# A decoder layer on eight cores: both attentions in one block, two norms from one variance, two GpSimd scalings with two operations

## The chip, the cores and the metric

The kernel runs on the 8 cores of one Trainium2 chip. Each core takes one of the 8 sequences (256 tokens of 512 features) and all weights. The metric is the device time in microseconds (us) of the slowest core; the time shown is the median of 3 runs. A profiled execution is longer than its span, which goes from the first to the last instruction of the slowest core.

## The reference

Three sublayers follow each other, and behind each the sum with the residual is normalised (layer norm without weights, epsilon 1e-5):

```python
x = _layernorm(x + _L0_attn_ref(x, cond, Wq, bq, Wkv, ...))       # 16 heads of 32, 256 keys, 8 bit rounding of q, k, v, p
x = _layernorm(x + _L0_xattn_ref(x, ctx_2048, ln_w, ln_b, ...))   # begins with _ln(x): (x - mu) * rsqrt(var + 1e-5) * w + b
x = _layernorm(x + _L0_ffn_ref(x, ln1_w, ln2_w, ...))             # begins with x * rsqrt(mean(x * x) + 1e-6) * w
```

The second sublayer has a self attention over the tokens and a cross attention over the 256 rows of ctx_2048 (8 groups of 2 heads of 128 each). Its inputs to the projections are divided by scales, clamped and rounded to fp8; its two attentions are concatenated, rounded to fp8 again and projected. The third is a gated feed-forward part of 2048 features, its gate modulated by a small causal attention.

So at both places between sublayers two norms follow one another: a layer norm, and then either another layer norm (before the second sublayer) or a root-mean-square norm (before the third).

## The kernel before

The kernel is written by engine: each stage (`first_attention` with names s1, in the profile `s_`; `second_attention`, `at_`; `feed_forward`, `ff_`) opens a block and writes for each engine the list of its instructions, with semaphores between them. The order on an engine is the order in which the lines are called. At the end of a stage all engines meet in a barrier, and its semaphores are cleared (`Mem.release`, L88 to L93). Tokens stand in 2 tiles of 128 rows. Tiles named `sh_` live through all stages: `x1` (the residual of the second sublayer), `x2` (that of the third, at first the input rows, then the transposed context), `xn` (normalised rows that TensorE transposes), the ring `raw` of 8 slots for weights as they are loaded, and `w_q`, `w_kv`, their high and low parts for two units of 4 slices.

Weights come through one queue of SyncE: a slot is loaded (`W.load`, L184), ScalarE makes the high part (`split_high`, L245) or scales the raw weights in place (`scale_raw`, L206), and VectorE or GpSimd makes the low part (`split_low`, L266 and L267). For two of the slices GpSimd scales itself (`split_low_scaled`, L256) and then subtracts (L258). In the first attention GpSimd scales the output weights in the same way (L441), casts them (L443) and subtracts (L445).

The end of the first attention: TensorE's last projection gives the sum with the residual (`add_residual`, L880); `moments(0, t)` takes statistics, aggregate and variance plus epsilon (L885 to L889); GpSimd takes the power -1/2 (L454); `normalise(0, t)` writes x1 (L893); `moments(1, t)` and `normalise(1, t)` do the same on x1 and write xn. Meanwhile ScalarE splits slices 4 to 7 and scales two slices of raw weights.

The start of the second attention: TensorE transposes xn (L1105); ScalarE scales and shifts it for each of four kinds (`scale_x`, L1281); VectorE rounds each of the first six halves in three instructions (`quantise_x`: L107, L112, L116, called roundings below), two for each kind; TensorE projects (L1120, L1142) when two halves are there, GpSimd in the meantime splits slices 4 to 7. Ahead of the roundings VectorE has a prelude (L1582 to L1588): small constants and the low parts of slice 3.

The end of the second attention: `sum_rows` (L1648 to L1655) makes the sum and its variance, `normalise_rows` (L1659) writes x2 and then its squares with their sum (`squares`, L1688); GpSimd scales, adds epsilon and takes the power (`power`, L1698, L1700); `M.normalise` (L1704) writes xn. ScalarE splits the first slices of the feed-forward weights (L245) as soon as the last projection is done. Behind the barrier TensorE transposes xn (L1861).

## Time and profile before

| | us |
|---|---|
| median of 3 runs (453.02 to 455.57) | 455.23 |
| the profiled execution | 453.66 |
| its span, slowest core (2 of 0 to 7; the others 446.9 to 450.6) | 451.9 |

| engine, core 2 | busy us | share of the span |
|---|---|---|
| TensorE (PE) | 372.5 | 82% |
| VectorE (DVE) | 340.9 | 75% |
| ScalarE (ACT) | 266.1 | 59% |
| GpSimd (POOL) | 178.0 | 39% |

The first attention takes up to about 104 us, the second up to about 325, the feed-forward part the rest. The mean granted clock of TensorE on core 2 is 0.894 of full speed. A timeline row gives the start, the time from the start of the first to the end of the last instruction that it merges, the engine, the line, the operation, the tiles (output <- inputs), their shape and the count; in square brackets stand the idle time of the engine just before and what ended it. PEq or POOLq L93 there is the barrier.

### The profile page before, as it was taken

The page shows a single profiled execution, that of the slowest core. Times are in us where ns is not written, and L with a number is a line of the kernel's source. Part 1 is how long each engine was busy: PE and PEld are TensorE (multiplying, and loading weights), DVE is VectorE, ACT ScalarE, POOL GpSimd, SP SyncE. Part 2 cuts the span into 40 slices and gives each one's busy share as a digit, 9 for nine tenths or more (in the row PEclk, how much of TensorE's full clock was granted, in tenths as well). Part 3 has the DMA queues.
Part 4 walks back from the last instruction along what each step waited for, and adds up shares of the span by engine and source line. Part 5 has one row for each costly group of instructions (what it writes and reads, how often), then busy time and mean ns, then how long its engine had stood idle before and what let it go on. Part 6 is the DMA issues. An engine that isn't in the chain of part 4 may idle for free. (4 is left out here: it accounts for less than half of the span.)

```text
span 451.9 us, 6915 instructions; the slowest of 8 cores (446.9 to 451.9 us)
## 1 busy us (share of the span) xinstructions
PE 372.5 (82%) x2216; PEld 303.3 (67%) x2216; DVE 340.9 (75%) x835; ACT 266.1 (59%) x616; POOL 178.0 (39%) x205
## 2 busy tenths in 40 slices
PE   4848579921867889899999999899388899899993
PEld 2446358811646767777777777667287898899982
DVE  0795988787968999888787879888756776665652
ACT  1325578565564568778668676785413774775710
POOL 1450780226586235454454423532451000015861
PEclk9988655675887899999999999999769999999998
DMA  8950520053463243243333426336271032083001
GB/s 194 303 180 7 184 81 15 7 181 69 166 186 132 83 159 102 87 146 118 108 96 94 105 82 185 97 99 224 97 220 48 3 94 94 4 272 102 1 1 46
DMA packets 22099, 50.52 MB, mean 112 GB/s; under 512 B 3664, under 2 KB 5248, under 8 KB 22016
## 3 DMA queue, kind: packets, MB, share of 16 engines
q1 hardware_dynamic: 22064, 50.08, 35.7%
q8 instruction: 18, 0.29, 0.3%
q14 instruction: 17, 0.14, 0.1%
HBM read 49.50 MB, written 0.52 MB: 111 GB/s over the span
## 5 line engine op out<-in xcount | busy, mean ns | idle before, releaser
L267 POOL TENSOR_TENSOR sh_w_kv<-sh_raw,sh_w_kv 128x512 fp32r<-128x512 f32 (+1 forms) x48 | 64.0, 1349 | 21.8 <-ACT sh_w_kv L245 21.6
L1120 PE MATMUL at_pq_ps<-sh_w_q,at_xq 128*128 128x512 f32 x128 | 36.2, 430 | 9.2 <-DVE at_xq L116 6.4
L1320 ACT ACTIVATE at_e<-at_s_ps,at_nmax 128x256 f32<-128x256 f32 x64 | 29.6, 484 | 17.3 <-DVE at_nmax L1541 17.3
L1120 PEld LDWEIGHTS at_pq_ps<-sh_w_q,at_xq 128*128 128x128 f32 x128 | 25.0, 205 | 14.8 <-DVE at_xq L116 6.8
L1831 POOL TENSOR_TENSOR ff_att<-sh_xn,ff_att 128x512 fp32r<-128x512 f32 x4 | 5.5, 1378 | 66.7 <-ACT ff_att L2108 66.7
L1193 PE MATMUL at_s_ps<-at_k_f,at_q_f 128*128 128x256 f32 x128 | 30.3, 380 | 1.2 <-ACT at_e L1320 1.2
L1193 PEld LDWEIGHTS at_s_ps<-at_k_f,at_q_f 128*128 128x128 f32 x128 | 24.1, 190 | 10.8 <-issue 8.2
L1221 PE MATMUL at_o_ps<-at_pT,at_v_f 128*128 128x512 f32 x64 | 30.1, 593 | 0.0
L1142 PE MATMUL at_pkv_ps<-sh_w_kv,at_xq 128*128 128x256 f32 x128 | 20.6, 323 | 11.3 <-DVE at_kn L1532 11.2
L1142 PEld LDWEIGHTS at_pkv_ps<-sh_w_kv,at_xq 128*128 128x128 f32 x128 | 18.9, 225 | 14.7 <-DVE at_kn L1532 14.3
L267 DVE TENSOR_TENSOR sh_w_q<-sh_raw,sh_w_q 128x512 fp32r<-128x512 f32 x24 | 26.3, 1116 | 2.7 <-ACT sh_w_q L245 2.7
L245 ACT ACTIVATE sh_w_q<-sh_raw,sh_w_scale 128x512 fp32r<-128x512 f32 x30 | 21.8, 731 | 9.6 <-DVE at_lnq L1605 5.9
L245 ACT CAST sh_w_kv<-sh_raw 128x512 fp32r<-128x512 f32 x40 | 25.0, 631 | 0.0
L1520 DVE TENSOR_SCALAR at_qn<-at_pq_ps,at_q_mv,at_q_rs 128x128 f32<-128x128 f32 x64 | 21.6, 399 | 2.2 <-POOL at_q_rs L1413 2.2
L1556 DVE TENSOR_SCALAR at_e<-at_e,at_rden 128x256 f32<-128x256 f32 x64 | 22.0, 406 | 0.6
L1409 POOL TENSOR_SCALAR at_q_ve<-at_q_mv 128x4 f32<-128x4 f32 x16 | 3.5, 220 | 44.9 <-DVE at_q_mv L1496 44.8
L1541 DVE TENSOR_REDUCE at_nmax<-at_s_ps 128x4 f32<-128x1024 f32 x16 | 19.5, 1218 | 1.9 <-PE at_s_ps L1193 1.9
L668 ACT ACTIVATE s_e_f<-s_s_ps,s_nmax,s_q_s 128x256 f32<-128x256 f32 x32 | 17.8, 564 | 5.2 <-DVE s_nmax L857 5.1
L1237 PE MATMUL at_pq_ps<-sh_w_q,at_xq 128*128 128x512 f32 x64 | 20.6, 404 | 0.0
L1147 PE MATMUL at_pkv_ps<-sh_w_kv,at_c_hi 128*128 128x512 f32 x64 | 20.3, 398 | 0.2 <-DVE at_kn L1532 0.2
L1237 PE MATMUL at_pq_ps<-sh_w_kv,at_xq 128*128 128x512 f32 x64 | 19.8, 391 | 0.0
L1330 ACT COPY at_pT<-at_pT_ps 128x1024 f32<-128x1024 f32 x16 | 16.5, 1028 | 5.3 <-PE at_pT_ps L1210 5.3
(311 smaller groups left out, 1096.9 us busy)
## 6 DMA issues: line engine op xcount, KB each, us to landing
sh_raw<-in_w_self SPq DMA_DIRECT2D x16, 512.0 KB, 7.5
sh_raw<-in_w_cross SPq DMA_DIRECT2D x16, 512.0 KB, 3.6
sh_raw<-in_wproj SPq DMA_DIRECT2D x16, 512.0 KB, 3.8
sh_raw<-in_w_gu SPq DMA_DIRECT2D x16, 512.0 KB, 3.7
sh_raw<-in_w_down SPq DMA_DIRECT2D x8, 512.0 KB, 5.5
sh_raw<-in_wqk SPq DMA_DIRECT2D x4, 512.0 KB, 4.2
sh_raw<-in_wkv SPq DMA_DIRECT2D x4, 256.0 KB, 6.5
sh_raw<-in_wq SPq DMA_DIRECT2D x4, 256.0 KB, 7.7
```

The source lines that it names most:

```text
L245: last = nc.scalar.mul(hi, src, scale) if scale is not None else nc.scalar.copy(hi, src)
L267: if scale is not None else ops.tensor_tensor(lo, src, f32(hi), ALU.subtract))
L1120: last = nc.tensor.matmul(pq_ps[j][:, :], xq8[:, 3 * kind, k, j * P:(j + 1) * P], w[:, d % 2, k, :], start=(k == 0 and y == 0), stop=(k == ...
L1142: last = nc.tensor.matmul(pkv_ps[:, cut], xq8[:, 1 + i, k, tok], w[:, d % 2, k, cut], start=(k == 0 and y == 0), stop=(k == KB - 1 and y = ...
L1147: last = nc.tensor.matmul(pkv_ps[:, :], c[:, k, tok], w[:, d % 2, k, :], start=(k == 0 and y == 0), stop=(k == KB - 1 and y == 2))
L1193: last = nc.tensor.matmul(s_ps[:, i, :], q_f[:, d % 2, u, i * P:(i + 1) * P], k_f[:, d % 2, keys], start=True, stop=True)
L1221: last = nc.tensor.matmul(o_ps[:, :, :].rearrange("p h t -> p (h t)"), v_f[:, d % NV, kt, cols], pT[:, kt, :, :].rearrange("p i c -> p (i ...
L1237: last = nc.tensor.matmul(pq_ps[j][:, :], cat_q[:, s % RING, h * SEQ + j * P:h * SEQ + (j + 1) * P], w[:, par, k, :], start=(s == 0 and h ...
L1320: last = nc.scalar.activation(e[u][:, i, :], s_ps[:, i, :], ACT.Exp, bias=nmax[u][:, i:i + 1], accum_out=den[u][:, i:i + 1])
L1520: last = nc.vector.tensor_scalar(qn[d % 2][:, j, c], pq_ps[j][:, c], q_mv[:, j, h, 0:1], q_rs[:, j, h:h + 1], ALU.subtract, ALU.mult)
L1541: nc.vector.tensor_reduce(nmax[u][:, :], s_ps[:, :, :], axis=AX.X, op=ALU.max, negate=True).then_inc(max_ready, 1)
L1556: last = nc.vector.tensor_scalar(e[u][:, i, :], e[u][:, i, :], rden[u][:, i:i + 1], None, ALU.mult)
```

## The change

Both attentions stand in one block. Their semaphores are collected in one list and cleared once, ahead of the feed-forward part; the first attention hands over three of them, which count tiles: xn is written, x1 is written, the residual is summed. SyncE waits for the last before it loads the small tables, the context (over the input rows) and further weights; TensorE and GpSimd wait for xn.

The two norms at each place come from one variance v: the first has the factor (v + 1e-5)^-1/2, and the second of the normalised rows, whose variance is v / (v + 1e-5), leads to (v (1 + eps) + 1e-5 eps)^-1/2 for both norms together, with eps = 1e-5 for the layer norm and 1e-6 for the root-mean-square norm. VectorE writes both sums beside each other, GpSimd takes both powers in one instruction, and VectorE writes first xn and then x1 or x2. The two scalings on GpSimd are written as a multiplication by the scale and one by 1.0, where they had one operation. Many semaphores that VectorE alone raised and waited for are replaced by one that counts.

```diff
-            nc.gpsimd.tensor_scalar(src, src, scale, None, ALU.mult).then_inc(self.scaled, 1)
+            nc.gpsimd.tensor_scalar(src, src, scale, 1.0, ALU.mult, ALU.mult).then_inc(self.scaled, 1)
...
-                nc.gpsimd.tensor_scalar(wp[:, f, :], wp[:, f, :], v_fs[:, f:f + 1], None, ALU.mult).then_inc(wp_scaled, 1)
+                nc.gpsimd.tensor_scalar(wp[:, f, :], wp[:, f, :], v_fs[:, f:f + 1], 1.0, ALU.mult, ALU.mult).then_inc(wp_scaled, 1)
...
+            def moments(t):
+
+                dve.wait_ge(y_sum, t + 1)
+                own(nc.vector.bn_stats(st[:, t, :], x1[:, t, :]))
+                own.settle()
+                own(nc.vector.bn_aggr(mv[:, t, :], st[:, t, :]))
+                own.settle()
+                nc.vector.tensor_scalar(ve[:, t, 0:1], mv[:, t, 1:2], 1.0 + EPS, EPS * EPS, ALU.mult, ALU.add).then_inc(ve_ready, 1)
+                nc.vector.tensor_scalar(ve[:, t, 1:2], mv[:, t, 1:2], EPS, None, ALU.add).then_inc(ve_ready, 1)
...
             add_residual(0)
-            moments(0, 0)
+            moments(0)
             W.split_low(dve, nc.vector, 2, 0)
             normalise(0, 0)
             add_residual(1)
-            moments(0, 1)
-            moments(1, 0)
+            moments(1)
+            W.split_low(dve, nc.vector, 2, 1)
             normalise(0, 1)
-            moments(1, 1)
             normalise(1, 0)
-            W.split_low(dve, nc.vector, 2, 1)
             normalise(1, 1)
+        return xn_ready, x1_ready, y_sum
...
         def _(sp):
+            sp.wait_ge(y_sum, TILES)
...
             def transpose_x():
+                pe.wait_ge(xn_ready, J)
...
+            pool.wait_ge(xn_ready, J)
             nc.gpsimd.memset(half[:, :], -0.5).then_inc(half_ready, 1)
...
-            M.set_half(pool)
             for j in range(J):
-                pool.wait_ge(o_ve_ready, j + 1)
-                nc.gpsimd.tensor_tensor(x_rs[:, j:j + 1], x_ve[:, j:j + 1], half[:, 0:1], ALU.pow).then_inc(o_rs_ready, 1)
-                M.power(pool, j)
+                pool.wait_ge(o_ve_ready, 2 * j + 2)
+                nc.gpsimd.tensor_tensor(x_rs[:, j, :], x_ve[:, j, :], half[:, 0:2], ALU.pow).then_inc(o_rs_ready, 1)
...
             sum_rows(0)
             third_attention_low(2, (0,))
-            normalise_rows(0)
+            normalise_for_feed_forward(0)
             sum_rows(1)
-            M.normalise(dve, 0)
             third_attention_low(2, (1,))
-            normalise_rows(1)
-            M.normalise(dve, 1)
+            normalise_for_feed_forward(1)
+            for j in range(J):
+                normalise_rows(j)
...
-        first_attention(nc, A, x1, W, folded, ident, x2, M.xn, affine)
-        second_attention(nc, A, W, M, ident, x1, x2, affine)
+        sems = []
+        with nc.Block() as block:
+            left = first_attention(nc, block, sems, A, x1, W, folded, ident, x2, M.xn, affine)
+            second_attention(nc, block, sems, left, A, W, M, ident, x1, x2, affine)
+        nc.clear_and_free_semaphores(sems)
+        nc.all_engine_barrier()
         feed_forward(nc, A, W, M, ident, folded, x1, x2, out, out_done)
```

The order of instructions shows what moves at the first seam. This is VectorE before, from the variance of tile 0 for the second norm (s_ve) over both second norms to the start of the second attention (at_tiny). A row has the line, the operation, the output and inputs, and the semaphores waited for (after the barrier those reuse the numbers of the first stage, and show its names):

```order
L889 TENSOR_SCALAR s_ve<-s_mv 128x1 [waits s1_mv_ready1]
L893 TENSOR_SCALAR sh_x<-sh_x,s_mv,s_rstd 128x512 [waits s1_rstd_ready0]
L885 BN_STATS s_st<-sh_x 128x6 [waits s1_normed0]
L887 BN_AGGR s_mv<-s_st 128x2 [waits s1_stats_ready1]
L889 TENSOR_SCALAR s_ve<-s_mv 128x1 [waits s1_mv_ready1]
L893 TENSOR_SCALAR sh_xn<-sh_x,s_mv,s_rstd 128x512 [waits s1_rstd_ready1]
L266 SCALAR_TENSOR_TENSOR sh_w_kv<-sh_raw,sh_w_scale,sh_w_kv 128x256 [waits sh_w_kv_hi_ready]
L266 SCALAR_TENSOR_TENSOR sh_w_kv<-sh_raw,sh_w_scale,sh_w_kv 128x256
L893 TENSOR_SCALAR sh_xn<-sh_x,s_mv,s_rstd 128x512 [waits s1_rstd_ready1]
L283 UNCONDITIONAL_BRANCH
L1473 UNCONDITIONAL_BRANCH [waits barrier_Pool_Activation_PE_DVE_SP_release]
L1582 MEMSET at_tiny 128x2
```

And VectorE now, from the only variance of tile 1, in its two forms:

```order
L884 TENSOR_SCALAR s_ve<-s_mv 128x1 [waits s1_own_line]
L885 TENSOR_SCALAR s_ve<-s_mv 128x1
L267 SCALAR_TENSOR_TENSOR sh_w_kv<-sh_raw,sh_w_scale,sh_w_kv 128x256 [waits sh_w_kv_hi_ready]
L267 SCALAR_TENSOR_TENSOR sh_w_kv<-sh_raw,sh_w_scale,sh_w_kv 128x256
L891 TENSOR_SCALAR sh_xn<-sh_x,s_mv,s_rstd 128x512 [waits s1_rstd_ready]
L891 TENSOR_SCALAR sh_x<-sh_x,s_mv,s_rstd 128x512 [waits s1_xn_ready,s1_rstd_ready] x2
L1469 UNCONDITIONAL_BRANCH
L1578 MEMSET at_tiny 128x2
```

The statistics of the second norm are gone, the split of w_kv stands ahead of the last norms, xn comes before x1, and only a branch, without a barrier, lies between the stages.

ScalarE at the same seam, before: the last high parts, the two scalings of raw weights, the barrier, the scaling of the transposed rows (at_cat).

```order
L245 ACTIVATE sh_w_kv<-sh_raw,sh_w_scale 128x256 [waits sh_raw_in7]
L245 ACTIVATE sh_w_kv<-sh_raw,sh_w_scale 128x256
L206 ACTIVATE sh_raw<-sh_raw,sh_w_scale 128x512 x2
L283 UNCONDITIONAL_BRANCH
L1272 UNCONDITIONAL_BRANCH [waits barrier_Pool_Activation_PE_DVE_SP_release]
L1281 ACTIVATE at_cat<-at_s_ps,sh_a_b,sh_a_w 128x256 [waits s1_wq_in0]
```

And ScalarE now:

```order
L246 ACTIVATE sh_w_kv<-sh_raw,sh_w_scale 128x256 [waits sh_raw_in7]
L246 ACTIVATE sh_w_kv<-sh_raw,sh_w_scale 128x256
L207 ACTIVATE sh_raw<-sh_raw,sh_w_scale 128x512 x2
L1269 UNCONDITIONAL_BRANCH
L1278 ACTIVATE at_cat<-at_s_ps,sh_a_b,sh_a_w 128x256 [waits at_xT_done]
```

The order of its work is the same; the barrier is gone, and the first scaling waits for the transposes alone.

VectorE at the second seam, before, from the sum of tile 1 (sh_x with at_scale) to the barrier:

```order
L1648 SCALAR_TENSOR_TENSOR sh_x<-at_pq_ps,at_scale,sh_x 128x512 [waits s1_mx_ready]
L1651 BN_STATS at_x_st<-sh_x 128x6 [waits s1_rounded]
L1653 BN_AGGR at_x_mv<-at_x_st 128x2 [waits s1_pT_done]
L1655 TENSOR_SCALAR at_x_ve<-at_x_mv 128x1 [waits s1_pT_ready]
L1704 TENSOR_SCALAR sh_xn<-sh_x,sh_rstd 128x512 [waits sh_rstd_ready]
L266 SCALAR_TENSOR_TENSOR sh_w_kv<-sh_raw,sh_w_ln,sh_w_kv 128x512 [waits sh_w_kv_hi_ready]
L1659 TENSOR_SCALAR sh_x<-sh_x,at_x_mv,at_x_rs 128x512 [waits s1_rden_ready]
L1688 SCALAR_TENSOR_TENSOR sh_xn,sh_ms<-sh_x 128x512 [waits s1_o_ready]
L1704 TENSOR_SCALAR sh_xn<-sh_x,sh_rstd 128x512 [waits sh_rstd_ready]
L1026 UNCONDITIONAL_BRANCH
L2166 UNCONDITIONAL_BRANCH [waits barrier_Pool_Activation_PE_DVE_SP_release]
```

And now, from the same sum:

```order
L1646 SCALAR_TENSOR_TENSOR sh_x<-at_pq_ps,at_scale,sh_x 128x512 [waits at_projected]
L1648 BN_STATS at_x_st<-sh_x 128x6 [waits at_own_line]
L1650 BN_AGGR at_x_mv<-at_x_st 128x2 [waits at_own_line]
L1652 TENSOR_SCALAR at_x_ve<-at_x_mv 128x1 [waits at_own_line]
L1654 TENSOR_SCALAR at_x_ve<-at_x_mv 128x1
L267 SCALAR_TENSOR_TENSOR sh_w_kv<-sh_raw,sh_w_ln,sh_w_kv 128x512 [waits sh_w_kv_hi_ready]
L1658 TENSOR_SCALAR sh_xn<-sh_x,at_x_mv,at_x_rs 128x512 [waits at_o_rs_ready]
L1663 TENSOR_SCALAR sh_x<-sh_x,at_x_mv,at_x_rs 128x512 [waits sh_normed] x2
L2288 UNCONDITIONAL_BRANCH
L2147 UNCONDITIONAL_BRANCH [waits barrier_Pool_Activation_PE_DVE_SP_release]
```

The squares and the normalisation by the root mean square are gone, both powers are waited for at once, and the two writes of x2 stand last ahead of the barrier.

## Rows read from the trace of the kernel before

**Rows 1.** Engine time by stretch: busy us (instructions), granted clock (PEclk), DMA share, GB/s

```profile
108.00:113.00 5.00, 0.01 (x1) 0.02 (x1) 4.79 (x9) 2.60 (x7) 4.72 (x4) 0.50 0.68 155
...
118.00:123.00 5.00, 3.14 (x20) 2.46 (x20) 4.62 (x24) 3.10 (x8) 2.86 (x5) 1.00 0.00 0
...
128.00:133.00 5.00, 2.81 (x17) 2.13 (x15) 3.09 (x16) 5.00 (x10) 3.70 (x5) 1.00 0.60 201
...
140.00:150.00 10.00, 6.70 (x40) 5.77 (x39) 7.92 (x27) 6.14 (x12) 4.77 (x6) 0.97 0.44 143
...
240.00:260.00 20.00, 19.77 (x97) 15.19 (x96) 17.22 (x59) 14.47 (x37) 10.03 (x14) 1.00 0.32 89
```

**Rows 2.** Timeline of TensorE at the first seam

```profile
112.98 5.68 PE L1120 MATMUL at_pq_ps<-sh_w_q,at_xq 128*128 128x512 f32 x16 [6.38 <-DVE at_xq L116]
...
118.73 2.15 PE L1142 MATMUL at_pkv_ps<-sh_w_kv,at_xq 128*128 128x256 f32 x16
```

**Rows 3.** Timeline of VectorE at the first seam

```profile
96.29 0.15 DVE L889 TENSOR_SCALAR s_ve<-s_mv 128x1 f32<-128x1 f32 x1
...
100.19 0.54 DVE L893 TENSOR_SCALAR sh_xn<-sh_x,s_mv,s_rstd 128x512 f32<-128x512 f32 x1
...
104.69 0.06 DVE L1582 MEMSET at_tiny<- 128x2 f32 x1 [3.95 <-PEq L93]
...
108.63 0.66 DVE L107 TENSOR_SCALAR at_cat<-at_cat 128x512 f16<-128x512 bf16 x1
...
110.29 1.34 DVE L107 TENSOR_SCALAR at_cat<-at_cat 128x512 f16<-128x512 bf16 x1
...
116.39 0.29 DVE L107 TENSOR_SCALAR at_cat<-at_cat 128x512 f16<-128x512 bf16 x1
...
118.50 0.88 DVE L1492 BATCH_NORM_STATS2 at_q_st<-at_pq_ps 128x6 f32<-128x128 f32 x4
```

**Rows 4.** Timeline of GpSimd at the first seam

```profile
105.58 2.79 POOL L267 TENSOR_TENSOR sh_w_q<-sh_raw,sh_w_q 128x512 fp32r<-128x512 f32 x2 [0.85 <-DVE sh_w_q L266]
...
108.46 1.62 POOL L256 TENSOR_SCALAR sh_raw<-sh_raw,sh_w_scale 128x512 f32<-128x512 f32 x1
...
110.17 1.31 POOL L258 TENSOR_TENSOR sh_w_q<-sh_raw,sh_w_q 128x512 fp32r<-128x512 f32 x1
...
113.48 1.27 POOL L258 TENSOR_TENSOR sh_w_q<-sh_raw,sh_w_q 128x512 fp32r<-128x512 f32 x1
```

**Rows 5.** Timeline of ScalarE at the first seam

```profile
102.03 1.32 ACT L206 ACTIVATE sh_raw<-sh_raw,sh_w_scale 128x512 f32<-128x512 f32 x2
...
105.78 3.76 ACT L1281 ACTIVATE at_cat<-at_s_ps,sh_a_b,sh_a_w 128x256 bf16<-128x256 f32 x8 [2.43 <-PE at_s_ps L1105]
```

**Rows 6.** Timelines of TensorE, VectorE and ScalarE at the second seam

```profile
318.36 0.61 PE L1237 MATMUL at_pq_ps<-sh_w_kv,at_xq 128*128 128x512 f32 x2
...
326.22 1.09 PE L1861 MATMUL ff_f_ps<-sh_ident,sh_xn 128*128 128x128 f32 x4 [7.25 <-PEq L93]
...
319.58 0.75 DVE L1648 SCALAR_TENSOR_TENSOR sh_x<-at_pq_ps,at_scale,sh_x 128x512 f32<-128x512 f32 x1
...
321.31 0.15 DVE L1655 TENSOR_SCALAR at_x_ve<-at_x_mv 128x1 f32<-128x1 f32 x1
...
324.65 0.49 DVE L1704 TENSOR_SCALAR sh_xn<-sh_x,sh_rstd 128x512 f32<-128x512 f32 x1 [0.94 <-POOL sh_rstd L1700]
...
323.31 0.71 ACT L245 ACTIVATE sh_w_kv<-sh_raw,sh_w_ln 128x512 fp32r<-128x512 f32 x1
```

**Rows 7.** GpSimd by line and form: busy us, mean ns, idle before and what ended it

```profile
L441 POOL TENSOR_SCALAR sh_raw<-sh_raw,s_v_fs 128x512 f32<-128x512 f32 x4 | 8.2, 2057 | 16.7 <-DVE s_v_fs L800 16.7
...
L443 POOL CAST sh_w_kv<-sh_raw 128x512 fp32r<-128x512 f32 x4 | 2.8, 694 | 0.3
```

**Rows 8.** Timeline of VectorE in the softmax loop of the first attention

```profile
49.83 1.27 DVE L857 TENSOR_TENSOR s_nmax<-s_mx,s_q_s 128x2 f32<-128x2 f32 x1
...
52.67 0.16 DVE L857 TENSOR_TENSOR s_nmax<-s_mx,s_q_s 128x2 f32<-128x2 f32 x1
```

More of the change, by code:

```diff
@@ L355, in first_attention @@
         q_proj, q_read, q_int, qT_done, qT_ready = (m.sem(n) for n in ("q_proj", "q_read", "q_int", "qT_done", "qT_ready"))
-        scored, mx_ready, nmax_ready, exped, rounded = (
-            m.sem(n) for n in ("scored", "mx_ready", "nmax_ready", "exped", "rounded"))
-        pT_done, pT_ready, pv_done, rden_ready = (m.sem(n) for n in ("pT_done", "pT_ready", "pv_done", "rden_ready"))
+        scored, nmax_ready, exped, rounded = (m.sem(n) for n in ("scored", "nmax_ready", "exped", "rounded"))
+        pT_done, pT_ready, pv_done = (m.sem(n) for n in ("pT_done", "pT_ready", "pv_done"))
         o_ready, oT_done, oT_hi_ready, oT_ready, out_proj = (
@@ L361, in first_attention @@
         x_added, y_sum = m.sem("x_added"), m.sem("y_sum")
-        stats_ready, mv_ready, ve_ready, rstd_ready, normed = ([m.sem(f"{n}{i}") for i in range(2)] for n in (
-            "stats_ready", "mv_ready", "ve_ready", "rstd_ready", "normed"))
-        cols_in, rsc_ready, cols_ready, f_last = (m.sem(n) for n in ("cols_in", "rsc_ready", "cols_ready", "f_last"))
-        shifted = m.sem("shifted")
+        ve_ready, rstd_ready, xn_ready, x1_ready, own_line = (
+            m.sem(n) for n in ("ve_ready", "rstd_ready", "xn_ready", "x1_ready", "own_line"))
+        cols_in, cols_ready = m.sem("cols_in"), m.sem("cols_ready")
         a_in, wo_in, wv_in, oa_zero, oa_done, oa_ready, vm_done, f_scaled, f_high, f_split = (
@@ L460, in _ @@
                 split_folded(KB + i, vm_w, vm_f, i)
-            for i in range(2):
-                for t in range(TILES):
-                    inverse_deviation(i, t)
+            for t in range(TILES):
+                inverse_deviations(t)
         @block.tensor
@@ L900, in scale_columns @@
-                dve.wait_ge(rsc_ready, 1)
-                shift_line(nc.vector.tensor_scalar(rsc[:, :, :], rsc[:, :, :], FP8_SHIFT, None, ALU.mult))
-                shift_line.settle()
+                own(nc.vector.reciprocal(rsc[:, :, :], cols[:, 2:6, :]))
+                own.settle()
+                own(nc.vector.tensor_scalar(rsc[:, :, :], rsc[:, :, :], FP8_SHIFT, None, ALU.mult))
+                own.settle()
                 for i, a in enumerate(affine):
@@ L1492, in stats_q @@
                     last = nc.vector.bn_stats(q_st[:, j, h, :], pq_ps[j][:, h * HD2:(h + 1) * HD2])
-                last.then_inc(q_stats[j], 1)
-                dve.wait_ge(q_stats[j], d + 1)
+                own(last)
+                own.settle()
                 for h in range(4):
@@ L1506, in stats_k @@
                     last = nc.vector.bn_stats(k_st[:, j, u, :], pkv_ps[:, u * HD2:(u + 1) * HD2])
-                last.then_inc(k_stats, 1)
-                dve.wait_ge(k_stats, t + 1)
+                own(last)
+                own.settle()
                 for u in range(GP):
@@ L1547, in invert @@
                 dve.wait_ge(exped, v + 1)
-                nc.vector.reciprocal(rden[u][:, :], den[u][:, :]).then_inc(rden_ready, 1)
+                own(nc.vector.reciprocal(rden[u][:, :], den[u][:, :]))
             def normalise_p(d, u):
@@ L1552, in normalise_p @@
                     return
-                v = GP * d + u
-                dve.wait_ge(rden_ready, v + 1)
+                own.settle()
                 for i in range(4):
@@ L1580, in quantise @@
                 fp8_widen(nc, cat_q[:, v % RING, :], y, back[:, 0:1]).then_inc(cat_quantised, 1)
+            own = Line(dve, own_line)
             line(nc.vector.memset(tiny[:, :], 2.0 ** -24))
@@ L1637, in _ @@
             dve.wait_ge(sc_in, 16)
-            nc.vector.tensor_tensor(scale[:, :], sc[:, 0:1], sc[:, 1:2], ALU.mult).then_inc(scale_ready, 1)
-            dve.wait_ge(scale_ready, 1)
+            own(nc.vector.tensor_tensor(scale[:, :], sc[:, 0:1], sc[:, 1:2], ALU.mult))
+            own.settle()
             for v in LAST_VISITS:
```

127 lines of the change are left out of this document (53 added, 74 removed).

## The prediction

> **What bounds the kernel now.** First the table of engine time by stretch [rows 1]: from 240 us on in the second attention TensorE is busy 19.77 of 20 us at the full granted clock of 1.00, so nothing there can be won by what this change touches. The stretches to look at are the two seams, where TensorE stands still: 108 to 113 us has 0.01 us of its work, and the first transposes of the feed-forward part at 326.22 waited 7.25 us [rows 6]. Then the timelines of each engine around the first seam. TensorE starts the projections of the second attention at 112.98 us [rows 2], and the row says for what it waited 6.38 us: the rounded rows (at_xq) that VectorE makes. VectorE left the first attention at 100.19 + 0.54 = 100.73 us and entered the second at 104.69 [rows 3]; GpSimd entered at 105.58 [rows 4]. ScalarE came last to the barrier: its two scalings of raw weights start at 102.03 and last 1.32, so 103.35 us, and its next work, the scaling of the transposed rows, starts at 105.78 [rows 5]. So the first barrier is held by ScalarE's weight splits, not by the norms. At the second seam VectorE is last: its final normalisation ends at 324.65 + 0.49 = 325.14 us, ScalarE ends at 323.31 + 0.71 = 324.02 [rows 6].
>
> **The first seam.** Three steps on VectorE (statistics, aggregate, addition) and a power on GpSimd go for each of the two tiles, and so do barrier and semaphore clearing. The normalised rows for TensorE now come from the first variance. VectorE has that of tile 1 at 96.29 + 0.15 = 96.44 us [rows 3], one more small addition follows, then two weight splits stand ahead of the waiting normalisation, so I put the second tile's end near 98.2 us, and the transposes right behind. This wins nothing by itself: late next is ScalarE, whose weight splits are in its program ahead of the rows' scaling, until 103.35. The scaling of the rows starts there instead of at 105.78, 2.43 earlier; its eight instructions take 3.76 together, so the first pair is ready 0.94 later, near 104.3.
>
> VectorE gains more than ScalarE. Before, its prelude (constants and three weight splits) stood behind the barrier, from 104.69 to 108.63, and the first rounding waited for it [rows 3]. Now the prelude can run from about 99.3 and, at its old 3.94 us, ends by 103.3, under ScalarE's work. The first rounding starts at 104.3 instead of 108.63: 4.3 us earlier.
>
> Some of that is given back, because GpSimd's splits now lie under the roundings and not under the prelude. A rounding (three instructions) takes 1.05 us in the clear: 116.39 to 118.50 holds two. The six took 108.63 to 118.50 = 9.87 us, so 9.87 - 6.30 = 3.57 us were lost, all while GpSimd worked, until 113.48 + 1.27 = 114.75 [rows 3, 4]: 3.57 lost in 6.12 us, 0.58 of each. GpSimd needs ScalarE's first raw scaling, at 102.03 + 0.66 = 102.7, and its 105.58 to 114.75 = 9.17 us of work then end at 111.9, or at 110.0 if the two scalings are as short as I take them below. Overlap 7.6 or 5.7 us, loss 4.4 or 3.3, end of the six at 104.3 + 6.3 + 4.4 = 115.0 or 113.9, a gain of 3.5 or 4.6. TensorE starts after the second rounding: 2.1 / 0.42 = 5.0 us after 104.3, so 109.3 instead of 112.98, and its sixteen matmuls and the key projection behind them (118.73 [rows 2]) come 3.7 earlier. The later of both decides: **3.6 us** saved, with 2.4 (ScalarE's shift alone) and 4.6 as its ends.
>
> One row, and then a rule. A rounding step that met a GpSimd subtraction took 1.34 us instead of 0.29, as long as the subtraction's 1.31; the step of 0.66 at 108.63 ended while GpSimd's scaling of 1.62 us still ran [rows 3, 4]. The Trainium skill (SBUF — State Buffer, "Who interferes with whom") says that VectorE in a two-port mode and GpSimd lock each other out for the whole instruction. The first row agrees, the second does not, so I take the measured loss. By the rule alone the gain nearly goes; that is the first rival below.
>
> The waits that are added: SyncE waits for the last residual sum (VectorE, before 96.3 us [rows 3]); behind it stand five small loads, the context and the weights of unit 2, which so far stood behind the barrier (104.69) and now come some 8 us earlier. Nobody needs them before step 1 of the second attention, behind the six roundings. They are hidden while the weights ScalarE splits up to 103.35 land ahead of them on the one queue; each us that those come later costs one us of the 3.6. GpSimd waits for the normalised rows near 98.2, and what is queued behind needs ScalarE's 102.7 anyway: nothing. TensorE's new wait has only its transposes behind it. Shared semaphores in place of single ones wait for the same instruction on the same engine: nothing.
>
> **The second seam.** The squares, two small powers, two small scalings and the separate root-mean-square normalisations go; two small additions come. TensorE's last projection matmuls end at 318.36 + 0.61 = 318.97 [rows 6]. VectorE took 319.58 to 321.31 + 0.15 = 1.88 us from the sum to the variance; it now begins when the matmuls end, so 320.85, one more small addition 320.9. The power costs 0.94 at most (the wait ahead of the normalisation at 324.65, which held a scaling too), with a weight split under it, and three normalisations follow at 0.49: about 323.4. Then ScalarE is last at 324.02, a time set by the same matmuls, and the barrier opens 325.14 - 324.02 = **1.1 us** earlier. Ends: nothing, if a longer clearing of both stages' semaphores takes it all, and 1.7, VectorE's own shift.
>
> **The two GpSimd scalings.** The wide form with two multiplications is in no row. Bounds: 0.69 us, the cast of the same shape, and 2.06 us, the mean of the old form in the first attention [rows 7]. I take 0.8, near the cast, which like the scaling reads one tile. That frees GpSimd for 4 x 1.25 = 5 us between 47 and 64 us, where it is waited for by nobody near; it sat idle 16.7 us before. What counts is VectorE beside it: a product of two tiny operands took 1.27 us where GpSimd subtracted (49.83) and 0.16 where it didn't (52.67) [rows 8]. Four subtractions remain, in other places: one more such meeting costs 1.1, two fewer give 2.2. I take **0.3 us** saved.
>
> **Sum.** 3.6 + 1.1 + 0.3 = 5.0 us. The profiled execution took 453.66 us (451.9 span and 1.76 around it), so it would take 448.7. The median of the runs, 455.23, lies 1.57 above that execution; the same 5.0 off it gives 450.2 us. I carry the shift to the end whole, since behind each seam the next work waits for engines, not for transfers.
>
> **Rivals.**
> A. The lock. Each GpSimd instruction stops the roundings for all its length: 104.3 + 6.3 + 7.6 = 118.2 instead of 118.5, only 0.3 is left of the first seam. With 1.1 and 0.3: 453.5 us. For it: the 1.34 us row. Against it: the 0.66 us row.
> B. More falls out. Roundings 4.6, second seam 1.7, softmax loop 2.2: 8.5, so 446.7 us. For it: VectorE has hardly any idle time from 108 to 113 us (4.79 of 5 [rows 1]). Against it: TensorE's start, 3.7 earlier at most by the measured loss.
> C. Slower, by the clock. Granted TensorE clock behind the first seam goes between its two levels: 0.50 (1.2 GHz) in 108 to 113 us after the long idle, 1.00 (2.4 GHz) in 118 to 123 [rows 1]. The Trainium skill (TensorE: Matmul & The Clock Gate, "Part 1: The HAM clock gate") names the low level as that of an idle array; the trace agrees. If, with the gaps in other places, the low level held on through the start of the second attention, the busy time at the high level in three stretches there, 3.14 + 2.81 + 6.70 = 12.65 us [rows 1], would double. Idle TensorE time in those 20 us, 7.35, can absorb some: 5.3 to 12.65 lost, 9.0 in the middle, 459.2 us. It decides against the change from 5.0 us on. Against it: the order of work and the idle lengths change little.
> D. The change does less than it says: the barrier goes, but the prelude isn't hidden, because VectorE's tail of four normalisations and the prelude run past 104.3. Then 2.4 + 1.1: 451.7 us.
>
> **Chances.** Forecast, 448 to 452.5 with D in it: 0.60. B: 0.18. A: 0.17, half of it beyond 0.5% faster. C: 0.05. A difference under 0.5% (2.3 us) can't be told from none here; that is 452.95 to 457.5. Faster 0.60 + 0.18 + 0.07 = 0.85, same 0.10, slower 0.05. The range that leaves 2 in 10 out goes from 446.2 (gain 9.0) to 453.9 (gain 1.3).
>
> **What would show it.** In the new profile: ScalarE's raw scalings end near 103.3 and the rows' scaling follows with no gap; VectorE's prelude ends before that; the first rounding starts near 104.3 and the projections near 109.3; the wide GpSimd scaling takes near 0.8 us; the second seam's first transposes come 7.25 - 1.1 = 6.1 us after the last projection matmul, with ScalarE ending last ahead of the barrier. Wrong would be: ScalarE kept waiting for its weights past 103.3, the six roundings over 11 us long, or the gain at 125 us gone again by 240.

## The result, and the profile after

The changed kernel takes **449.47 us** in the median against 455.14 for the kernel before, run in the same series: a ratio of 0.9891 (95% interval 0.9869 to 0.9914), some 5 us less. The ratio compares only runs in which no die had a lower clock and longer spans than the other (one run of each kernel, 469.52 and 486.54 us, is left out), so it is not quite the quotient of the medians. The forecast was 450.2 (446.2 to 453.9). The profiled execution takes 448.7 us, its span on the slowest core (4) is 446.5, and the busy times there are TensorE 366.6, VectorE 336.3, ScalarE 266.0 and GpSimd 169.6 us.

The time is that of the slowest of eight cores, and the cores differ by some 2 us from run to run. A second number is steadier: the mean span of all cores over the same runs. It is 449.1 us before and 444.8 after (4.3 less; the standard error of such a mean is 0.1 to 0.5 for the kernels below). The 449.1 is taken from the four series of the experiments, which ran on three chips; in each the kernel before ran too, with means of 448.8 to 449.3. The kernel after was timed in its own series alone, so a difference from it of up to some 0.5 us is not told from none.

The first seam after, core 4, ScalarE's timeline (start, us, engine, line, operation, tiles, count, idle before). It answers [rows 5]:

```profile
97.06 0.72 ACT L246 ACTIVATE sh_w_q<-sh_raw,sh_w_scale 128x512 fp32r<-128x512 f32 x1 [0.56 <-DMA sh_raw<-in_w_self]
97.69 3.29 ACT L246 ACTIVATE sh_w_kv<-sh_raw,sh_w_scale 128x256 fp32r<-128x256 f32 x8
100.88 1.32 ACT L207 ACTIVATE sh_raw<-sh_raw,sh_w_scale 128x512 f32<-128x512 f32 x2
102.11 3.71 ACT L1278 ACTIVATE at_cat<-at_s_ps,sh_a_b,sh_a_w 128x256 bf16<-128x256 f32 x8
```

The gap of 2.43 us between the raw scalings and the rows' scaling is gone. The splits still wait for their weights (0.56 us for a DMA in the first row). VectorE and GpSimd at the same place, the answers to [rows 3, 4]:

```profile
100.00 0.17 DVE L1584 TENSOR_SCALAR at_back<-at_tiny_h 128x2 f32<-128x2 f16 x1
103.20 1.19 DVE L108 TENSOR_SCALAR at_cat<-at_cat 128x512 f16<-128x512 bf16 x1 [3.03 <-ACT at_cat L1278]
104.42 0.76 DVE L113 TENSOR_SCALAR at_cat<-at_cat 128x512 uint16<-128x512 uint16 x1
105.22 1.45 DVE L117 TENSOR_SCALAR at_xq<-at_cat,at_back 128x512 fp32r<-128x512 f16 x1
106.59 0.28 DVE L108 TENSOR_SCALAR at_cat<-at_cat 128x512 f16<-128x512 bf16 x1
106.90 0.59 DVE L113 TENSOR_SCALAR at_cat<-at_cat 128x512 uint16<-128x512 uint16 x1
107.52 1.45 DVE L117 TENSOR_SCALAR at_xq<-at_cat,at_back 128x512 fp32r<-128x512 f16 x1
108.89 0.28 DVE L108 TENSOR_SCALAR at_cat<-at_cat 128x512 f16<-128x512 bf16 x1
...
113.10 0.89 DVE L1488 BATCH_NORM_STATS2 at_q_st<-at_pq_ps 128x6 f32<-128x128 f32 x4
114.02 0.38 DVE L1492 BATCH_NORM_AGGREGATE at_q_mv<-at_q_st 128x2 f32<-128x6 f32 x4
115.37 0.89 DVE L1488 BATCH_NORM_STATS2 at_q_st<-at_pq_ps 128x6 f32<-128x128 f32 x4 [0.97 <-PE at_pq_ps L1117]
```

```profile
101.76 2.48 POOL L268 TENSOR_TENSOR sh_w_q<-sh_raw,sh_w_q 128x512 fp32r<-128x512 f32 x2 [4.08 <-ACT sh_raw L207]
104.34 0.70 POOL L257 TENSOR_SCALAR sh_raw<-sh_raw,sh_w_scale 128x512 f32<-128x512 f32 x1
105.12 1.26 POOL L259 TENSOR_TENSOR sh_w_q<-sh_raw,sh_w_q 128x512 fp32r<-128x512 f32 x1
106.48 0.86 POOL L257 TENSOR_SCALAR sh_raw<-sh_raw,sh_w_scale 128x512 f32<-128x512 f32 x1
107.43 1.26 POOL L259 TENSOR_TENSOR sh_w_q<-sh_raw,sh_w_q 128x512 fp32r<-128x512 f32 x1
```

VectorE's prelude ends at 100.17, 3.03 us before it is needed. The first rounding starts right when ScalarE's first pair is there. Each long step (1.19, 0.76, 1.45, 0.59, 1.45) lies under a GpSimd instruction and ends 0.15 to 0.3 us behind it; the four roundings after 108.69 take 1.05 each. TensorE's first seam, and the second seam on three engines, to set beside [rows 2, 6]:

```profile
109.03 6.30 PE L1117 MATMUL at_pq_ps<-sh_w_q,at_xq 128*128 128x512 f32 x16 [9.49 <-DVE at_xq L117]
115.17 2.08 PE L1139 MATMUL at_pkv_ps<-sh_w_kv,at_xq 128*128 128x256 f32 x16
...
320.83 1.09 PE L1842 MATMUL ff_f_ps<-sh_ident,sh_xn 128*128 128x128 f32 x4 [6.60 <-PEq L2292]
```

```profile
318.57 0.71 ACT L246 ACTIVATE sh_w_kv<-sh_raw,sh_w_ln 128x512 fp32r<-128x512 f32 x1
```

```profile
317.48 0.55 DVE L1658 TENSOR_SCALAR sh_xn<-sh_x,at_x_mv,at_x_rs 128x512 f32<-128x512 f32 x1 [0.59 <-POOL at_x_rs L1467]
317.95 0.99 DVE L1663 TENSOR_SCALAR sh_x<-sh_x,at_x_mv,at_x_rs 128x512 f32<-128x512 f32 x2
```

The transposes now wait 6.60 us instead of 7.25 (L2292 is the barrier). ScalarE ends last at 319.28, VectorE at 318.94, and the transposes start 1.55 us behind ScalarE. Before, they started 1.08 behind the last engine, VectorE.

**One table for all runs.** Weights land on each core at another moment, so one core of one execution tells little. All numbers but the first column are means over the eight cores of the profiled execution, each read from such timelines. *Later of two*: the moment from which the queries' second statistics can run, which is the later of two means over the cores: the six roundings' end, read as the start of the first statistics, plus these (0.89 + 0.38 = 1.27 us, V for VectorE), and the end of the sixteen query matmuls, read as the start of the key projection (T for TensorE). *Behind ScalarE*: the same, counted from the end of its two raw scalings, where their place is unchanged. *Rest*: from the later of two to the last projection matmul of the second attention. *Seam 2*: from there to the first transposes.

| kernel | mean span | later of two | behind ScalarE | rest | seam 2 |
|---|---|---|---|---|---|
| before | 449.1 | 116.63 V | 16.42 | 199.2 | 7.25 |
| after | 444.8 | 113.41 T | 13.16 | 199.0 | 6.60 |
| e1 one operation | 445.6 | 113.27 V | 13.08 | 198.9 | 6.60 |
| e2 barrier | 447.9 | 115.53 T | 15.51 | 199.1 | 6.60 |
| e3 clear late | 444.9 | 111.75 T | 12.53 | 199.1 | 6.07 |
| e4 hold | 445.7 | 114.13 V | 13.46 | 198.9 | 6.60 |
| e5 raw first | 444.3 | 112.54 T | | 199.0 | 6.60 |
| e6 rows first | 444.1 | 112.57 T | | 199.0 | 6.61 |
| e7 constants | 442.9 | 111.67 T | | 197.8 | 6.62 |
| e8 seam 2 | 445.9 | 113.26 T | 13.00 | 199.3 | 5.38 |
| e9 all | 442.5 | 112.47 T | | 197.8 | 5.40 |
| e10 seam 2, later | 444.0 | 112.97 T | 12.76 | 199.3 | 5.38 |
| e11 norms apart | 445.0 | 113.69 T | 14.56 | 199.0 | 6.61 |
| e12 all again | 442.6 | 113.34 T | | 197.8 | 5.40 |

The rest is 198.9 to 199.3 us in every kernel that leaves the step behind alone. So, to within these 0.4 us, the first seam is worth what moves the later of two. Before to after that is 116.63 - 113.41 = 3.2 us; the last projection matmul comes 315.82 - 312.39 = 3.4 earlier. With 0.65 at the second seam and 0.2 in the feed-forward part that makes some 4.2, so the 4.3 of the mean span is accounted for.

### The profile page after: what moved, and what is told of

Same layout as the page of the kernel before. It is cut to its first block and busy times, and to the rows that moved or that the text cites. A ratio compares the mean times of both kernels' runs of the same rounds, so it can differ in the third digit from the quotient of the medians.

```text
span 446.5 us, 6878 instructions; the slowest of 8 cores (442.7 to 446.5 us)
## 1 busy us (share of the span) xinstructions
PE 366.6 (82%) x2214; PEld 298.8 (67%) x2216; DVE 336.3 (75%) x829; ACT 266.0 (60%) x616; POOL 169.6 (38%) x198
## 5 line engine op out<-in xcount | busy, mean ns | idle before, releaser
L1288 ACT COPY at_v_f<-at_pkv_ps 128x256 f32<-128x256 f32 x16 | 6.0, 374 | 26.2 <-PE at_o_ps L1218 13.2
```

## The experiments

The theory: ScalarE's weight splits set the start of the second attention, the missing barrier lets its rows' scaling and VectorE's prelude run on, and GpSimd beside the roundings takes part of it back. The rivals: the shorter GpSimd scalings carry the gain, or the fused norms do.

**e1, both GpSimd scalings with one operation again.**

```diff
-            nc.gpsimd.tensor_scalar(src, src, scale, 1.0, ALU.mult, ALU.mult).then_inc(self.scaled, 1)
+            nc.gpsimd.tensor_scalar(src, src, scale, None, ALU.mult).then_inc(self.scaled, 1)
...
```

> The kernel after, with both GpSimd scalings as one multiplication again. Main theory (ScalarE's weight splits held the first barrier, and the missing barrier is what saves): the two wide scalings of the first seam go from 0.70 and 0.86 us back to some 1.6 each, 1.7 us more GpSimd work, at 0.58 us of VectorE time for each us beside it 1.0 us on the first seam; nothing in the softmax loop. Some 450.4 us against 449.5, ratio to before 0.991. Rival (the shorter scalings carry the gain): 453 us or more, ratio 0.995 to 1.

450.92 us, ratio 0.9908 (0.9875 to 0.9942), mean span 0.7 more with 0.45 of error: the rival, with a ratio of 0.995 or more, falls. Behind ScalarE the first seam ends 0.1 us earlier, where 1.0 later was expected. Core 4, GpSimd and VectorE:

```profile
105.40 1.81 POOL L257 TENSOR_SCALAR sh_raw<-sh_raw,sh_w_scale 128x512 f32<-128x512 f32 x1
107.30 1.26 POOL L259 TENSOR_TENSOR sh_w_q<-sh_raw,sh_w_q 128x512 fp32r<-128x512 f32 x1
```

```profile
105.48 0.75 DVE L113 TENSOR_SCALAR at_cat<-at_cat 128x512 uint16<-128x512 uint16 x1
106.27 0.48 DVE L117 TENSOR_SCALAR at_xq<-at_cat,at_back 128x512 fp32r<-128x512 f16 x1
106.67 0.69 DVE L108 TENSOR_SCALAR at_cat<-at_cat 128x512 f16<-128x512 bf16 x1
107.39 1.31 DVE L113 TENSOR_SCALAR at_cat<-at_cat 128x512 uint16<-128x512 uint16 x1
```

Two steps end while the long scaling still runs and a third 0.15 us behind it, together 0.86 us longer than in the clear (1.92 against 0.29 + 0.49 + 0.28); one waits out the whole subtraction (1.31 against 0.29). The short scaling in the kernel after cost 0.47 (0.76 against 0.29). With the long form the six roundings end 0.7 us later behind ScalarE, but the subtractions come later too, the first two roundings suffer less and TensorE starts 0.6 earlier. Both ways the later of two is the same.

**e2, a barrier between the attentions again, without clearing.**

```diff
         with nc.Block() as block:
             left = first_attention(nc, block, sems, A, x1, W, folded, ident, x2, M.xn, affine)
+        with nc.Block() as block:
             second_attention(nc, block, sems, left, A, W, M, ident, x1, x2, affine)
```

> The kernel after, with two blocks, so a barrier between the attentions again, though without a clearing of semaphores there; norms and scalings stay as after. Main theory: the rows' scaling starts about 1.1 us behind ScalarE's last raw scaling, VectorE's prelude stands behind the barrier again (1.3 to 3.9 us ahead of the first rounding), so the first seam loses 2 to 3.5 of what it gained; the second seam keeps its 0.65: 451.8 to 453 us, ratio 0.993 to 0.995. Rival (the fused norms or the shorter scalings carry the gain): 450 us or less, ratio 0.989 to 0.990.

452.56 us, ratio 0.9957 (0.9938 to 0.9975): 3.1 of the 4.3 us of mean span are gone with the barrier alone, though norms and scalings are those of after. Behind ScalarE the seam takes 15.51 instead of 13.16. Core 4, ScalarE and VectorE:

```profile
99.28 1.32 ACT L207 ACTIVATE sh_raw<-sh_raw,sh_w_scale 128x512 f32<-128x512 f32 x2
102.38 3.76 ACT L1278 ACTIVATE at_cat<-at_s_ps,sh_a_b,sh_a_w 128x256 bf16<-128x256 f32 x8 [1.78 <-PE at_s_ps L1102]
```

```profile
101.28 0.06 DVE L1578 MEMSET at_tiny<- 128x2 f32 x1 [3.02 <-PEq L2288]
...
105.02 0.17 DVE L1584 TENSOR_SCALAR at_back<-at_tiny_h 128x2 f32<-128x2 f16 x1
105.22 0.68 DVE L108 TENSOR_SCALAR at_cat<-at_cat 128x512 f16<-128x512 bf16 x1
```

The rows' scaling starts 1.78 behind ScalarE's end (1.1 was expected; 2.43 with the clearing before), and the prelude stands behind the barrier again and ends 0.03 ahead of the first rounding. This shows the missing barrier as the cause of most of the gain.

**e3, the first attention's semaphores cleared at the very end.**

```diff
-        sems = []
+        sems, early = [], []
...
-            left = first_attention(nc, block, sems, A, x1, W, folded, ident, x2, M.xn, affine)
+            left = first_attention(nc, block, early, A, x1, W, folded, ident, x2, M.xn, affine)
...
+        nc.clear_and_free_semaphores(early)
+        nc.all_engine_barrier()
```

> The kernel after, but the first attention's semaphores are cleared at the very end, so that the second seam clears only the second attention's, as before. In the kernel after the first feed-forward transposes start 1.55 us behind ScalarE's end on all cores; in the one before, 1.08 behind VectorE's end. Theory 'clearing': the 1.55 falls to 1.1 to 1.3. Rival 'ScalarE as the last to arrive costs more': it stays at 1.55. The time is within 0.5 us of the kernel after either way, with up to 0.5 added at the end.

449.67 us, ratio 0.9889 (0.9863 to 0.9915). Core 4, ScalarE's end (316.60 + 0.70 = 317.30) and TensorE:

```profile
316.60 0.70 ACT L246 ACTIVATE sh_w_kv<-sh_raw,sh_w_ln 128x512 fp32r<-128x512 f32 x1
```

```profile
318.33 1.08 PE L1842 MATMUL ff_f_ps<-sh_ident,sh_xn 128*128 128x128 f32 x4 [6.07 <-PEq L2292]
```

The gap behind ScalarE falls from 1.55 to 1.03 us (1.1 to 1.3 expected) and the seam from 6.60 to 6.07, on all cores. Clearing both stages' semaphores at once costs 0.5 us there; that ScalarE is the last to arrive costs nothing. The time is the same, the clearing only moved.

**e4, GpSimd held until the second rounding.**

```diff
             pool.wait_ge(W.q_ready, KB)
+            pool.wait_ge(x_quantised, 2)
             for s in range(KB, 2 * KB):
```

> The kernel after, with GpSimd's four weight splits of the first seam held until the second rounding is done. Theory (GpSimd beside the roundings makes them slow): the first two roundings take 2.1 us instead of 5.7 on the slowest core, the projections start 3 to 3.5 us earlier, and the loss moves to roundings three to six (4.2 us become 6 to 8), so that the statistics of the queries start at the earliest 1 us sooner: 448.5 to 449.5 us, ratio 0.987 to 0.989. Rival (the roundings are slow for another reason, such as ScalarE's scaling of the next rows beside them): the first two still take over 4 us and the projections start less than 1.5 us earlier.

450.98 us, ratio 0.9918 (0.9889 to 0.9946), above the 448.5 to 449.5 that were expected. The first two roundings take 2.2 us instead of 5.6, and TensorE starts 3.8 us earlier behind ScalarE, so GpSimd made them slow. Yet the attention ends 0.25 us later behind ScalarE: the same loss falls on roundings three to six, VectorE becomes the later of two (13.46 instead of 13.16), and TensorE's earlier start is worth nothing.

**e5, e6, e7: what stands ahead of the first rounding, and a wait behind.** e5 moves ScalarE's raw scalings ahead of its eight small splits; e6 moves these splits behind the scaling of the first four row halves too; e7 also makes the affine constants on GpSimd and moves VectorE's two steps on the smoothing factors one normalisation later. Each has the edits of the one before; the cuts show what is new.

```diff
+            for s in range(KB, KB + 2):
+                W.scale_raw(act, s, 0)
             act.wait_ge(out_proj, TILES)
             for s in range(KB, 2 * KB):
                 W.split_high(act, s, 1)
-            for s in range(KB, KB + 2):
-                W.scale_raw(act, s, 0)
```

```diff
-            for s in range(KB, 2 * KB):
-                W.split_high(act, s, 1)
...
             for i in range(HALVES):
+                if i == XRING:
+                    for s in range(KB, 2 * KB):
+                        W.split_high(act, s, 1)
                 scale_x(i)
```

```diff
...
-            for i, f in enumerate((SCALE, SCALE, 1.0, 1.0)):
-                nc.vector.tensor_scalar(lnq[:, :, i], lnc[:, :, i], f, None, ALU.mult).then_inc(consts_ready, 1)
...
+            pool.wait_ge(lnc_in, 64)
+            for i, f in enumerate((SCALE, SCALE, 1.0, 1.0)):
+                nc.gpsimd.tensor_scalar(lnq[:, :, i], lnc[:, :, i], f, 1.0, ALU.mult, ALU.mult).then_inc(lnq_ready, 1)
...
```

> The kernel after, with ScalarE's two raw scalings moved ahead of its eight small key and value splits, so that GpSimd can start its weight splits some 2.8 us sooner on the slow cores, while VectorE still waits for rows. Theory (all GpSimd work beside the six roundings costs 0.58 us per us, wherever it falls): the first two roundings take about 3.4 us instead of 5.7 and the six end 1.5 us sooner; since the projections too start 2 us sooner, the end of the attention follows by 1.3 to 1.5: 448 to 448.5 us, ratio 0.984 to 0.986. Rival (the held start of GpSimd showed it: the last projection stays 212.1 to 212.4 us behind ScalarE, whatever the roundings do): no change, 449.5 us.

> As the run with the raw scalings first, and the small key and value splits moved behind ScalarE's scaling of the first four transposed rows. Theory (behind the missing barrier the first rounding waits for ScalarE's splits alone): on cores whose weights land late the first rounding starts 2 to 2.7 us sooner, as soon as the transposes and VectorE's prelude allow; with GpSimd's work beside it the six end about 3 us sooner than in the kernel after, and the time is 446.5 to 447.5 us, ratio 0.981 to 0.984. Rival (VectorE's prelude, now beside GpSimd, takes ScalarE's place): the first rounding is at most 1 us sooner and the time 448 to 449.5.

> As the run with the rows first, and the four small multiplications that make the query and key affine constants moved from VectorE, where ScalarE waits 5 us for them, to GpSimd's idle time, the two steps on the smoothing factors one normalisation later. Theory (VectorE's queue is what step 1 of the second attention waits for): 1.5 us sooner from there on, 445 to 446 us, ratio 0.978 to 0.981. Rival (step 1 waits for TensorE and GpSimd's powers, not for VectorE): no change against the run with the rows first.

e5 448.29 (0.9891, 0.9858 to 0.9923), e6 447.97 (0.9880, 0.9842 to 0.9919), e7 446.22 us (0.9864, 0.9807 to 0.9921). In mean span e5 wins 0.6, not 1.3, and e6 0.8, not 2 to 3 (0.4 and 0.6 if each is taken from the kernel before of its own series). The rival of e6 holds. GpSimd's splits now lie beside VectorE's prelude, which ends at 101.7 in e6 in the mean of the cores instead of 99.6 and holds the first rounding: 101.7 in both kernels. e7 wins 1.2 more (1.5 expected), and the rest is 1.2 shorter (197.8 instead of 199.0): there VectorE's queue was waited for, as expected.

**e8 and e10, a shorter second seam.** Both move ScalarE's last eight splits behind the second barrier, and VectorE's two last normalisations to one place (e8) or another (e10) of the feed-forward part.

```diff
-            for s in range(QK_UNIT * KB, (GU_UNIT + 1) * KB):
+            for s in range(QK_UNIT * KB, GU_UNIT * KB):
...
-            for j in range(J):
-                normalise_rows(j)
...
             keep_high(1)
+            weights_high(GU_UNIT, range(KB))
...
```

> The kernel after, with ScalarE's last eight weight splits and VectorE's two last normalisations moved from ahead of the second barrier into idle time behind it. Theory (ScalarE's splits, ending 5.05 us behind the last projection, hold that barrier): the first transposes come 5.3 to 5.5 us behind the last projection instead of 6.60, the feed-forward part takes as long as before, and the time is 448.2 to 448.6 us, ratio 0.985 to 0.987. Rival (the moved work comes late for the feed-forward part's first weights): the seam is shorter, but the feed-forward part longer by as much, 449.5 us.

> The run with the shorter second seam again, with VectorE's two last normalisations put behind the first maxima of the feed-forward part instead of beside GpSimd's subtraction of 4.63 us. Theory (VectorE's normalisation cannot run while that subtraction holds the way to the shared memory): the two normalisations take 1.0 us instead of 2.6 to 6.8, the feed-forward part takes 122.0 us from its first transposes again instead of 123.8, the seam keeps its 5.38: 448.0 to 448.6 us, ratio 0.985 to 0.987. Rival (ScalarE's eight splits behind the barrier make the feed-forward part late): it stays at 123 us or more and the time is 449.5 or more.

e8 451.37 us (0.9949, 0.9921 to 0.9977), e10 449.60 (0.9880, 0.9845 to 0.9916). The seam takes 5.38 us in both, as expected. In e8 that was more than lost again. Its core 1, GpSimd and VectorE; then VectorE of e10, core 4:

```profile
323.70 2.11 POOL L1800 CAST ff_b_w<-ff_kept 96x2048 fp32r<-96x2048 f32 x1 [3.69 <-DMA ff_kept<-in_b]
325.89 4.63 POOL L1802 TENSOR_TENSOR ff_b_w<-ff_kept,ff_b_w 16x2048 fp32r<-16x2048 f32 x1
```

```profile
323.97 6.83 DVE L2225 TENSOR_SCALAR sh_x<-sh_x,sh_xn_mv,sh_xn_rs 128x512 f32<-128x512 f32 x2
```

```profile
336.49 1.00 DVE L2229 TENSOR_SCALAR sh_x<-sh_x,sh_xn_mv,sh_xn_rs 128x512 f32<-128x512 f32 x2
```

Two normalisations that take 1.00 us in the clear took 6.83: the first met GpSimd's cast of 2.11 us, the second its subtraction of 4.63, and each ended 0.3 us behind it (326.09 and 330.81). TensorE then waited 3.21 us for VectorE on that core. The feed-forward part takes 123.8 us from its first transposes, in the mean of the cores, against 122.0 after. In e10 it takes 122.7, not 122.0, so a part of the shorter seam is still lost there; to what stays open. The mean span of e10 is 0.8 under the kernel after, of 1.2 expected; the median does not show it.

**e11, the first attention's norms apart, in one block.** Two statistics, two variances and two powers for each tile again, as in the kernel before.

```diff
...
-            moments(0)
+            moments(0, 0)
             W.split_low(dve, nc.vector, 2, 0)
             normalise(0, 0)
             add_residual(1)
-            moments(1)
-            W.split_low(dve, nc.vector, 2, 1)
+            moments(0, 1)
+            moments(1, 0)
             normalise(0, 1)
+            moments(1, 1)
             normalise(1, 0)
+            W.split_low(dve, nc.vector, 2, 1)
             normalise(1, 1)
```

> The kernel after, with the first attention's two norms apart again (two statistics, two variances, two powers for each tile, as in the kernel before), still in one block. Theory (the norms were hidden under ScalarE's splits): the second tile's rows come 2.5 us later, some 7.1 us behind TensorE's end, the transposes end 9.1 us behind it, so the rows' scaling waits for them on cores whose weights land early (up to 3 us) and hardly on the slow ones (0 to 0.5): the time is 449.5 to 450.2 us, ratio 0.989 to 0.991, the last projection 0.7 to 1.0 us later in the mean of the cores. Rival (without the barrier the norms are the bound): 2 to 2.5 us later on all cores, 451.5 to 452.

449.92 us, ratio 0.9891 (0.9857 to 0.9926), as after. Counted from TensorE's end of the first attention the later of two comes 0.55 us later (0.7 to 1.0 was expected, at the last projection), and the mean span is 0.1 longer: the fused norms alone bring little here. In this execution the weights landed early (ScalarE ends at 99.13 instead of 100.25), and the rows' scaling waits 0.7 us for the transposes in the mean, so most of the 1.4 in the column behind ScalarE is ScalarE's own shift.

**e9 and e12, all edits joined.** These join e7, e10, and a third edit: three small steps that make VectorE's scaling constant are moved into the first attention.

> The run with the constants on GpSimd, with two things more: the three steps that make VectorE's scaling constant (one of them took 1.23 us beside a GpSimd subtraction) moved into the first attention, and the shorter second seam, with VectorE's two last normalisations put where GpSimd is idle. Theory: 1.4 us at the first seam and 1.2 at the second on top of 446.2, so 443.5 to 445 us, ratio 0.974 to 0.979. Rival (ScalarE's rows or TensorE's slow projections take VectorE's place at the first seam, and the feed-forward part gives the second back): 445.5 to 446.5.

> The kernel of the run before last that joined all edits, once more. Theory (the edits save some 2.4 us on every core, and the slowest core is the one whose TensorE gets its full clock back late, near 91 us instead of near 77, which happens to single cores of any of these kernels and costs some 6 us): the mean span of the eight cores is 442 to 443 us again, against 444.8 after and 449.2 before, and the median of the times lies between 446 and 449.5 us, by how many runs hold such a core. Rival (the edits themselves make one core late): a core some 5 us above the mean in nearly every run, and a median of 449 us or more.

449.27 us (0.9875, 0.9842 to 0.9908) and 448.61 (0.9856, 0.9825 to 0.9888): mean spans 442.5 and 442.6, some 2.3 under the kernel after but only 0.3 to 0.4 under e7 (442.9, with 0.4 of error), where 2.6 was expected, and the medians are hardly lower (443.5 to 445 was expected of e9), since the slowest core lies 4.5 and 3.6 us above the mean, against 2.7 after and 3.5 before. Stretches of e12 with busy times and granted clock (PEclk), core 3 (span 447.0) and core 0 (442.8):

```profile
75.00:80.00 5.00, 5.00 (x37) 4.52 (x38) 4.22 (x13) 3.94 (x12) 0.00 (x0) 0.50 0.00 0
80.00:85.00 5.00, 5.00 (x32) 4.51 (x30) 4.20 (x11) 4.18 (x13) 0.00 (x0) 0.50 0.02 3
85.00:90.00 5.00, 5.00 (x38) 4.74 (x36) 1.78 (x5) 1.38 (x2) 2.19 (x4) 0.50 0.00 0
```

```profile
75.00:80.00 5.00, 5.00 (x38) 4.14 (x36) 4.23 (x13) 4.00 (x12) 0.00 (x0) 0.50 0.00 0
80.00:85.00 5.00, 4.61 (x46) 3.52 (x47) 4.67 (x13) 4.93 (x15) 0.00 (x0) 0.98 0.01 3
85.00:90.00 5.00, 4.54 (x45) 4.08 (x43) 4.23 (x10) 2.47 (x7) 2.61 (x5) 1.00 0.17 43
```

The third column from the end is the clock: 0.50 (1.2 GHz) up to 90 us on core 3, though TensorE is busy all the time, and 0.98 from 80 us on core 0. Cores 1 and 4 look like core 3, and these three have the longest spans. Such cores are found in seven of the fourteen profiled executions of this document: they have the full clock from 86 to 95 us, where the others have it by 82. In each of the seven one of them is the slowest core (in e2 one of two that tie), and they are 2.7 to 6.5 us longer than the others in the mean. So a part of each time is which core gets its full clock back late in the first attention; what makes it late is not shown. Whether the edits make that more frequent stays open: the kernel before has two such cores, the kernel after none, e1 and e12 three each. A version that is surely faster than the kernel after in the time that counts was not reached.

## Why the prediction was right or wrong

- **ScalarE holds the first seam, its rows' scaling follows without a gap, VectorE's prelude hides under it:** shown by the rows above and by e2. On the cores whose weights land early (5 and 7) GpSimd's splits start beside the prelude, which then is last by up to 1.7 us: what case D describes, by another cause. Those are not the slow cores.
- **The sum of the first seam, 3.6:** measured 3.2 to 3.4, from another split. The roundings end 4.0 us earlier (3.5 to 4.6 forecast), but TensorE's start wins 2.6 behind ScalarE instead of 3.7. The step that failed is "2.1 / 0.42 = 5.0 us" for the first two roundings, which took 5.6 in the mean and 5.8 on the six cores where GpSimd runs beside them from the start: the loss is not spread evenly, a VectorE step waits out the GpSimd instruction it meets. The rest of the miss is the first rounding, 1.0 us behind ScalarE on six cores as forecast, but 2.7 on cores 5 and 7. That the later of both decides was right (e4 and the rest column show it), but it is TensorE's moment now, where by the forecast's own figures the roundings, with the statistics behind them, would have been the later.
- **The lock, rival A:** more of it was true than the prediction allowed. The steps under a subtraction wait for its end (1.45 after, 1.31 in e1, and in e8 the two normalisations that took 6.83 instead of 1.00); between two GpSimd instructions VectorE gets a step in, so not all is lost. The row that spoke against it, a step of 0.66 under the long scaling, belongs to that one form: in e1 two steps end under it, and none ends under the short form after, where 0.29 became 0.76. The Trainium skill (SBUF — State Buffer, "Who interferes with whom") says that of GpSimd and VectorE in a two-port mode whoever issues first holds the shared pair of ports for its whole instruction, and the other is fully stopped. e8 agrees (6.83 us instead of 1.00), the long one-operation scaling of e1 (1.81 us, with two steps ending under it) does not.
- **The second seam, 1.1:** measured 0.65. The mechanism held (ScalarE last, 5.05 us behind the last projection), the term was mis-sized: the sum left the longer clearing at its lower end only, and e3 measures it at 0.5.
- **The wide GpSimd scaling, 0.8:** 0.70 and 0.86. Its worth in the softmax loop, 0.3: none was seen. TensorE ends the first attention at 91.83 instead of 91.80 in the mean of the cores (92.06 in e1); as two cores before and three in e1 had their clock back late, 0.3 could be hidden in that.
- **The norms, nothing by themselves:** 0.55 us at the first seam and 0.1 in the mean span (e11). The counting semaphores were not tried by themselves.
- **The added wait of SyncE:** its loads cost nothing seen; the raw scalings end at 100.25 instead of 100.21 in the mean.
- **Rival C, the clock:** behind the first seam it did not fall for longer: the mean granted clock from 92 to 160 us is 0.81 in the mean of the cores, against 0.78 before. The low level is not only that of an idle array, as the rival took it: see the rows of e12. **The shift to the end whole:** the feed-forward part takes 122.0 us from its first transposes, 122.2 before.

The errors of the terms (0.2 to 0.4, 0.45 and 0.3 too much) have one sign and are covered by the range. That the time came out within 1 us of 450.2 is partly luck: the terms measure 4.2 us and not 5.0, and the rest of the 5 comes from the slowest core, which lies 2.7 us above the mean after and 3.5 before. The forecast has no term for that. In the profiled execution before, the slowest core (2) had the half clock, 0.50, until 85 us, with TensorE busy 5.00 of 5 us; after, every core had the full one from 77 to 80. Whether the change has a part in this is not shown.

## What to carry to other kernels

A merged block is worth what its late engine stops waiting for, and the new bound is the later of two chains: price both to the place where they meet, and test each by freeing it alone. GpSimd's subtractions and casts can hold a VectorE instruction beside them until they end (here a step of 0.49 took 1.45): put them where VectorE waits for others, and keep long GpSimd instructions away from urgent VectorE work. A barrier's price includes the clearing that follows it (2.43 us to ScalarE's next work with it, 1.78 without), and merging stages moves that price to the next barrier (0.5 us in e3).
